# Two chained blocks on four 128 x 128 images: TensorE's products regrouped, two power operations joined, a group normalization moved

### What is the reference?

```python
def block0(u):                       # per pixel, over its channels
    t = ln(u, g0, b0)
    y1 = ln(t, g1, b1)
    t = t + (sigmoid(y1) * y1) @ W_out.T
    wht = ln(t, g2, b2) @ W_whiten.T
    k = square(relu(wht @ W_key.T))  # 512 hidden channels
    r = sigmoid(wht @ W_recep.T)
    return t + r * (k @ W_value.T)

def block1(u):                       # per pixel
    q, k, v = Wq @ u, Wk @ u, Wv @ u # 64 channels each
    num = exp(B) @ (exp(k) * v)
    den = exp(B) @ exp(k)
    return Wm @ (q * num / den)

x = x + 2 * block0(gn(x))
x = x + block1(gn(x))
```

### What does the change do?

On TensorE, a step no longer begins with the value products 1 and 2 in a row: each of the four value products now stands alone between transposes, keys and the gate, and the keys stay in pairs. On ScalarE the four u copies go ahead of Silu, and the fourth relu goes to the end. On GpSimd, the powers for the first and the third layer norm, 128x4 each, become one of 128x8 over adjacent buffers. On VectorE the third norm's moments come behind the first norm's statistics, and the group norm parts and some additions change places. Around block 1, a new function `enter` does the biases (for the last two images) and the first key projection ahead, the first denominator is issued one pair earlier, and the group norm of image 3 goes in among the first pairs of the last stretch instead of ahead of them; work of the resumed pipeline moves into the halted stretches. The load of the second image starts once the first image has landed.

```diff
-        def run(step, layer_1):
...
+        def run(step, enter, layer_1):
 
             for g in range(ALL + LAG):
+                if g == ALL + LAG - 1:
+                    enter(IMAGES - LAST, LAST, ALL + LAG)
                 step(g)
                 if starts_layer_1(g):
+                    enter(g // TILES - 1, 1, g)
                     layer_1(g // TILES - 1, 1, g)
             layer_1(IMAGES - LAST, LAST, ALL + LAG)
...
+            sp.wait_ge(first_loaded[FIRST - 1], 16)
             load(1, 0)
...
-                if not behind:
-                    values(n5, 1)
-                    values(n5, 2)
                 if on(g, 1):
                     if behind:
-                        pe.wait_ge(ys_ready, pairs_done * 2 - 1)
+                        pe.wait_ge(ys_ready, pairs_done * 2 - 3)
                     wait(pe, gx_ready, n1 + 1)
                     wait(pe, u_ready, n1)
                     transpose_pieces(bank[0], gx).then_inc(pix_done, 1)
                 if not behind:
+                    values(n5, 1)
+                if on(g, 3):
+                    wait(pe, tanh_ready, n5 + 1)
+                    wait(pe, t1_ready, n3 + 1)
+                    transpose_pieces(bank[6], t1).then_inc(tback_done, 1)
+                if not behind:
                     keys(n4, 0)
                     keys(n4, 1)
-                values(n5, 3)
+                    values(n5, 2)
                 if on(g, 2):
                     wait(pe, silu_ready, n2)
                     if behind:
-                        pe.wait_ge(ys_ready, pairs_done * 2)
+                        pe.wait_ge(ys_ready, pairs_done * 2 - 2)
                     if norm_at(g, 1):
                         small_free(*norm_at(g, 1))
                     wait(pe, normed_ready[1], n2 + 1)
                     transpose_pieces(bank[1], normed[1]).then_inc(back_done[1], 1)
-                if on(g, 3):
-                    wait(pe, tanh_ready, n5 + 1)
-                    wait(pe, t1_ready, n3 + 1)
-                    transpose_pieces(bank[6], t1).then_inc(tback_done, 1)
+                values(n5, 3)
                 keys(n4, 2)
                 keys(n4, 3)
                 if on(g, 2):
+                    if behind:
+                        pe.wait_ge(ys_ready, pairs_done * 2)
                     wait(pe, t1_ready, n2)
                     wait(pe, silu_ready, n2 + 1)
                     if n2 == 0:
@@ -381,14 +394,40 @@
                 if on(g, 4):
                     wait(pe, acc_ready, n3 + 1)
                     product(bank[6][:, :], piece(HJ)).then_inc(r_done, 1)
-                if norm_at(g, 0):
-                    group_norm(*norm_at(g, 0))
-                if not starts_layer_1(g):
-                    values(n4, 0)
                 if on(g, 3):
                     wait(pe, z_lo_ready, n3)
                     wait(pe, normed_ready[2], n3 + 1)
                     transpose_pieces(bank[7], normed[2]).then_inc(back_done[2], 1)
+                if not starts_layer_1(g):
+                    values(n4, 0)
+                if norm_at(g, 0):
+                    group_norm(*norm_at(g, 0))
+
...
+            def enter(b, images, g):
+
+                pe.wait_ge(gn_dve, (norms_before(b, 1) + 1) * GN_DVE)
+                pe.wait_ge(qkv_ready, b + 1)
+                if images > 1:
+                    wait(pe, t1_ready, g - 1)
+                    biases(q_bank, b)
+                wait(pe, relu_ready, g - 3, HJ)
+                project(k_bank, 1, b, 0, False).then_inc(kb_done, 1)
...
 
-                    if p == 0:
-                        pe.wait_ge(qkv_ready, b + 1)
...
-                        project(k_bank, 1, p, False).then_inc(kb_done, 1)
+                        if p > 0:
+                            need(swap_ready, p)
+                            project(k_bank, 1, b, p, False).then_inc(kb_done, 1)
                         need(v_ready, p)
-                        project(v_bank, 2, p, True).then_inc(vb_done, 1)
+                        project(v_bank, 2, b, p, True).then_inc(vb_done, 1)
                     if p == 0:
-                        wait(pe, t1_ready, g - 1)
-                        biases(q_bank, b)
-                        if images > 1:
-                            wait(pe, silu_ready, ALL)
-                            group_norm(b + 1, 1)
+                        if images == 1:
+                            wait(pe, t1_ready, g - 1)
+                            biases(q_bank, b)
+                        wait(pe, z_lo_ready, g - 2)
+                        denominator(0)
                     if pair_on(p, 1, pairs):
-                        if p == 1:
-                            wait(pe, z_lo_ready, g - 2)
-                        need(e_ready, p)
-                        need(rec_ready, p - 1)
-                        mix(den_bank, e[(p - 1) % 2], False).then_inc(den_done, 1)
+                        if p > 1:
...
@@ -466,15 +491,21 @@
                         need(ratio_ready, p - 2)
                         need(ev_ready, p)
                         mix(num_bank[(p - 1) % 2], ev_swap, True).then_inc(num_done, 1)
+                    if p == 1 and images > 1:
+                        wait(pe, silu_ready, ALL)
+                        group_norm(b + 1, 1)
                     if p == 2:
                         pe.wait_ge(bias_ready, b + 1)
-                        if images > 1:
-                            pe.wait_ge(gn_dve, (norms_before(b + 1, 1) + 1) * GN_DVE)
-                            biases(bank[1], b + 1)
                     if p == 3:
                         wait(pe, u_ready, g)
                         wait(pe, silu_ready, g - 1)
-                        pe.wait_ge(bias_ready, b + images)
+                        if images > 1:
+                            small_free(b + 1, 1)
+                    if p == 4 and images > 1:
+                        need(ys_ready, 2, 2)
+                        pe.wait_ge(gn_dve, (norms_before(b + 1, 1) + 1) * GN_DVE)
+                        biases(bank[1], b + 1)
...
+                    elif more:
+                        last_product(p - 3, (bank[7], bank[2]))
+                        need(swap_ready, PAIRS)
+                        keys(g - 3, 0)
+                        need(v_ready, PAIRS)
+                        keys(g - 3, 1)
...
-                if on(g, 2):
-                    wait(act, w_done, n2)
-                    wait(act, back_done[1], n2 + 1)
-                    f(s[:, :], bank[1][:, :], ACT.Silu, bias=b1, scale=g1).then_inc(silu_ready, 1)
...
+                if on(g, 2):
+                    wait(act, w_done, n2)
+                    wait(act, back_done[1], n2 + 1)
+                    f(s[:, :], bank[1][:, :], ACT.Silu, bias=b1, scale=g1).then_inc(silu_ready, 1)
                 if not behind_layer_1(g):
                     norm(2, n3)
                 if norm_at(g, 2) and norm_at(g, 2)[1]:
                     scale_weights(norm_at(g, 2)[0])
                 relu(n4, 2)
-                relu(n4, 3)
+                if on(g, 0) and not starts_layer_1(g):
+                    input_affine(g)
                 if on(g, 3):
-                    wait(act, r_done, n3)
+                    wait(act, k_done, n3, HJ)
                     wait(act, back_done[2], n3 + 1)
                     f(z_hi[:, :], bank[7][:, :], ACT.Copy).then_inc(z_hi_ready, 1)
-                if on(g, 0) and not starts_layer_1(g):
-                    input_affine(g)
                 if on(g, 4):
                     wait(act, ff_ready, n4)
                     wait(act, r_done, n4 + 1)
                     f(th[:, :], bank[6][:, :], ACT.Tanh, bias=half_bias_r[:, :], scale=0.5).then_inc(tanh_ready, 1)
+                relu(n4, 3)
+
+            def enter(b, images, g):
+
+                f(warm[:, :], vec[:, 0:1], ACT.Exp)
...
+            def powers(third, first):
+
+                has_third, has_first = 0 <= third < ALL, 0 <= first < ALL
+                if has_third:
+                    wait(pool, normed_ready[2], third)
+                    wait(pool, moment_ready[2], third + 1)
+                if has_first:
+                    wait(pool, u_ready, first)
+                    wait(pool, moment_ready[0], first + 1)
+                if has_third and has_first:
+                    tt(rstd_20[:, :], moment_20[:, 1::2], minus_half[:, :], ALU.pow).then_inc(rstd_ready[0], 1)
+                elif has_first:
+                    tt(rstd[0], moment[0][:, 1::2], minus_half[:, 0:PIECES], ALU.pow).then_inc(rstd_ready[0], 1)
+                elif has_third:
+                    tt(rstd[2], moment[2][:, 1::2], minus_half[:, 0:PIECES], ALU.pow).then_inc(rstd_ready[2], 1)
+
...
+            def third_shift(n, alone):
+
+                if 0 <= n < ALL:
+                    negate(2)
+                    wait(pool, minus_ready[2], n + 1)
+                    if alone:
+                        wait(pool, rstd_ready[2], alone_before(n) + 1)
+                    else:
```

(157 more changed lines are left out.)

65 lines of the change are left out of this document (33 added, 32 removed).

### Where does the old version spend its time?

How to read it: one execution, slowest core, us unless ns; L and a number is a source line. 1 busy time by engine, 2 the same in 40 slices (tenths; PEclk the granted TensorE clock), 3 DMA queues, 4 the chain that set the end, 5 groups by cost and what they waited for, 6 DMA issues and landing times.

```text
span 1672.9 us, 28754 instructions
## 1 busy us (share of the span) xinstructions
PE 1589.5 (95%) x7630; PEld 962.0 (58%) x7630; DVE 1454.1 (87%) x4711; ACT 1441.7 (86%) x2971; POOL 1402.5 (84%) x1747
## 2 busy tenths in 40 slices
PE   1799999999999999999899999999999999999997
PEld 1576667666226667666423667666666676652221
DVE  6699999888898999988798999998888888858996
ACT  2799999999778999989877999999999999967775
POOL 1699999998678999989777999999999999966776
PEclk9999999999999999999999999999999999999999
DMA  8300000000252000000035000000000000001323
GB/s 311 120 1 1 1 1 1 1 1 1 88 221 95 1 1 1 2 1 1 1 151 228 25 1 2 1 1 1 2 1 1 1 1 1 1 1 51 127 101 126
DMA packets 12494, 70.12 MB, mean 42 GB/s; under 512 B 1584, under 2 KB 2992, under 8 KB 5168
## 3 DMA queue, kind: packets, MB, share of 16 engines
q1 hardware_dynamic: 10368, 67.11, 10.2%
q10 hardware_dynamic: 1968, 1.19, 0.2%
HBM read 34.74 MB, written 33.55 MB: 41 GB/s over the span
## 4 chain that ended last, share of the span: by engine, by line
PE 35%; POOL 27%; ACT 23%; issue 7%; DVE 5%; DMA 1%; SPq 0%; POOLq 0%; ACTq 0%; DVEq 0%
PE bank L281 19%; POOL kk L669 10%; ACT normed L544 8%; PE bank L338 7%; POOL rstd L681 7%; ACT kk L565 6%; ACT u L584 5%; ACT s L578 4%; POOL t_even L704 4%; POOL t_odd L704 4%; PE bank L285 3%; PE bank L327 2%; PE bank L328 2%; PE bank L329 2%; DVE rec L910 2%
## 5 line engine op out<-in xcount | busy, mean ns | idle before, releaser
L338 PE MATMUL bank<-kk,value_t 128*128 128x512 f32 x1024 | 525.9, 612 | 5.7 <-POOL kk L669 4.6
L669 POOL TENSOR_TENSOR kk<-kk 128x512 f32<-128x512 f32 x512 | 527.0, 1040 | 4.6 <-ACT kk L565 4.2
L681 POOL TENSOR_TENSOR rstd<-moment,minus_half 128x4 f32<-128x4 f32 x384 | 394.3, 1027 | 4.2 <-DVE moment L804 3.9
L565 ACT ACTIVATE kk<-bank,bias_kr 128x512 f32<-128x512 f32 x512 | 321.9, 682 | 3.4 <-PE bank L329 3.4
L327 PE MATMUL bank<-z_hi,wkr_hi 128*128 128x512 f32 x640 | 285.5, 446 | 0.0
L328 PE MATMUL bank<-z_hi,wkr_lo 128*128 128x512 f32 x640 | 252.8, 395 | 0.0
L329 PE MATMUL bank<-z_lo,wkr_hi 128*128 128x512 f32 x640 | 252.6, 395 | 0.0
L338 PEld LDWEIGHTS bank<-kk,value_t 128*128 128x128 f32 x1024 | 170.9, 188 | 129.1 <-POOL kk L669 101.9
L910 DVE RECIPROCAL rec<-bank 128x512 f32<-128x512 f32 x64 | 214.9, 3358 | 34.7 <-PE bank L281 34.2
L544 ACT ACTIVATE normed<-t,shift,rstd 128x128 f32<-128x128 f32 x512 | 212.4, 503 | 0.5 <-POOL shift L685 0.5
L285 PEld LDWEIGHTS bank<-cst,normed 128*128 128x128 f32 x1024 | 127.7, 142 | 145.6 <-issue 136.0
(11 more groups left out here) (92 smaller groups left out, 2985.8 us busy)
## 6 DMA issues: line engine op xcount, KB each, us to landing
out<-xs SPq DMA_DIRECT2D x32, 1024.0 KB, 3.9
xs<-x SPq DMA_DIRECT2D x24, 1024.0 KB, 4.6
xs<-x SPq DMA_DIRECT2D x16, 512.0 KB, 12.0
key_t<-w_key_t ACTq DMA_DIRECT2D x1, 256.0 KB, 7.9
value_t<-w_value_t ACTq DMA_DIRECT2D x1, 256.0 KB, 18.6
cst<-consts ACTq DMA_DIRECT2D x1, 135.5 KB, 10.7
row<-rows ACTq DMA_DIRECT2D x1, 128.0 KB, 3.6
qkv_t<-w_qkv_t ACTq DMA_DIRECT2D x1, 96.0 KB, 12.7
```

The lines of the kernel that those rows point to most:

```text
L338: mm(bank[5][:, :], value_t[:, piece(j)], kk[:, j * TILE:(j + 1) * TILE], start=(j == 0), stop=(j == HJ - 1)).then_inc(v_done, 1)
L565: f(kk[:, j * TILE:(j + 1) * TILE], bank[3 + j % 2][:, :], ACT.Relu, bias=bias_kr[:, j:j + 1]).then_inc(relu_ready, 1)
L669: tt(k, k, k, ALU.mult).then_inc(k_ready, 1)
L681: tt(rstd[i][:, :], var, minus_half[:, :], ALU.pow).then_inc(rstd_ready[i], 1)
```

### What were the times without the change?

| what | value |
| --- | --- |
| time, median of 3 runs | 1673.06 us (1672.33 to 1676.72) |
| the profiled execution: its own time, its span | 1674.78 us, 1672.9 us |
| PE (TensorE matmul) busy | 1589.5 us, 95% |
| DVE (VectorE) busy | 1454.1 us, 87% |
| ACT (ScalarE) busy | 1441.7 us, 86% |
| POOL (GpSimd) busy | 1402.5 us, 84% |
| mean granted TensorE clock | 0.993 of full speed |
| chain that ended last | PE 35%, POOL 27%, ACT 23%, issue 7%, DVE 5% |

### What was predicted before the run?

TensorE was taken to bound the step of block 0. Some 22 us from the steps and 11 us at the entries into block 1 made 33 us, so 1640 us, with a range from 1615 to 1666 us.

### What happened to the run time?

Change in run time: -1.6%.

The changed kernel takes 1645.76 us (median of 4 runs, 1644.86 to 1647.29) against 1672.69 us, a ratio of 0.9835 with a 95% interval of 0.9817 to 0.9853: 27 us faster.

What follows compares the result with a forecast made beforehand.

Steps and rivals of the forecast that it cites:

- its one hole of 0.18 us a step: Block 0, two value products in a row on TensorE: a 0.18 us wait for GpSimd's square, which the change removes.
- The shorter power: GpSimd in block 0: eight columns in about 1.67 us instead of 2.07 us, 0.40 us a step, no further gain.
- the loop of waits that feeds the squares: Block 0: waits ahead of GpSimd's squares, which 0.40 us less power work a step would loosen, without further gain.
- 11 us at the entries into block 1: Entries into block 1: 5 us at the last entry and some 3 us at each of two halted stretches, 11 us together.
- 3 us at each of the two halts: The two halted stretches around block 1: some 3 us to be saved at each.
- 5 us at the last entry: Last entry into block 1: 5 us won of VectorE's 5.79 us wait for the first denominator.
- 22 us for some 125 steps: Steps of block 0: about 0.18 us of TensorE's wait removed in each of some 125 steps, 22 us in all.
- The other side: Block 0: TensorE's output product waits for Silu behind u, costing 21 us, time 1683 us; chance of slower 0.11.

### Why the prediction came out right, and where its reasons did not

The main cause of the 27 us: before, the step of block 0 was held at 9.73 us by a loop of waits that TensorE has no part in. It runs from t0 (an addition on GpSimd) through three squares and the three powers on GpSimd to u, the four scaling copies on ScalarE, and on to the next t0. In 124 of 128 steps u starts 0.11 to 0.12 us behind the end of the last power, and t0 0.4 us later than GpSimd is free for it, since it waits for u. With the change the step takes 9.56 us, and TensorE has no idle time in it, while GpSimd waits 0.16 us for VectorE ahead of the joined power: the old loop no longer sets the step. That takes the shorter power and new orders together. With the whole change but the joined power the kernel took 1663.4 us, with u waiting for the second power again, and with the whole change 1645.8 us: the joined power is worth 17.6 us there. No part that was tried alone in the kernel before helps: the joined power alone took 1678.5 us, TensorE's new order alone 1765.9 us, u ahead of Silu alone 1756.0 us, all slower than the 1673 us of before, as each of them brings a new wait.

- *TensorE sets the pace, and its one hole of 0.18 us a step closes.* The size was right: 101 ordinary steps fell from 9.73 to 9.56 us, 17.4 us of the 28.4 us that the span lost, and TensorE has no visible hole left in one. The cause was not. The hole was read as a wait that regrouping removes; with the regrouping alone that wait is gone, and the gx transposes wait 0.68 us for ScalarE instead, in steps of 10.47 us. What failed is the step from "the one hole on the fullest engine" to "this order sets the step". The chain of waits of before closed a loop of 9.74 us from one t0 to the next, through GpSimd and ScalarE and not through TensorE, and that was not read. The square that TensorE waited for lies on that loop; the hole was its echo.
- *The shorter power is no further gain, since TensorE bounds the step.* Its length was right, 1.67 us forecast and 1.64 us measured. Alone it is a loss of 0.3%, since it waits 0.7 us for the later of two norms' moments. But within the change it carries about two thirds of the gain (17.6 of 27 us), as without it u waits 0.2 us in a step for the second power. That it loosens the loop of waits that feeds the squares was the right mechanism; it was priced at nothing because the loop was not held to be the limit.
- *11 us at the entries into block 1.* Mis-sized: of 3 us at each of the two halts and 5 us at the last entry, the halts gave 1.8 us in sum, and behind the last gx 2.4 us were lost. The 3 us a halt had been taken from no row. At the last entry the first denominator did come 4.6 us earlier, but the group norm of image 3 was put behind the second pair's products on TensorE, where it waits 2.58 us for VectorE, still at the first reciprocal; the clock then falls, and eight projections take 3.68 instead of 1.94 us. Before, the clock fell there too, one pair earlier, and the eight projections took 3.26 us. VectorE's idle time moved from the first reciprocal (5.79 us) to the second (5.69 us), which comes 2.2 us later than before. With the group norm's product one pair later the end of the kernel behind the last gx took 208.2 us, against 211.2 us before and 213.6 us with the change.
- *22 us for some 125 steps.* The 101 ordinary steps gave 17.4 us. The 20 irregular ones gave 11.6 us, 8.4 in the 16 steps around group norms and 3.2 in the first four, where 0.18 us a step would be 3.6 us. Of these 11.6 us, 6.0 us go when Silu is put back ahead of u. Together the steps gave 29.0 us, 7 more than forecast, and the entries -0.6 us, 11.6 less. That these two misses offset each other is luck: nothing in the prediction ties them.
- *The other side: Silu behind the u copies makes TensorE's output product wait.* With u ahead of Silu alone in the kernel before this does happen, and worse than priced: the output product waits 0.67 us and the step takes 10.46 us. In an ordinary step of the change it does not: Silu starts at 1099.41 us and lasts 0.80 us, and the output product starts at 1100.61 us with no idle time ahead of it.

What is open: which of the orders is needed for which loop. In the ordinary steps the order of Silu and u is not needed: with Silu back ahead of u they still take 9.56 us. TensorE's order cannot be taken back alone: with it put back the kernel took 2152.6 us, as VectorE's new order then waits for a transpose that comes late. VectorE's order and ScalarE's gx ahead of z_hi were not tried one by one. That gx must come earlier once its transposes lead the step is read from the wait of 0.68 us, and was not run.

### What carries over to other kernels?

In a pipeline over several engines that are all over 80% busy, look for the loop that closes in exactly one step in the chain of waits before naming a bound: a small wait on the fullest engine can be that loop's echo. Where two waits end within 0.1 us of each other the chain names only one of them, so compare the distances with a run in which one of them is gone. Such orders are one design: a part moved alone can cost 5% or more and still belong to a gain, so a part is judged by taking it out of the finished whole as well as by putting it in alone. Work that is moved off an idle stretch gains only if its inputs are ready where it is put, for an engine that works in order holds all behind it.

### What did the runs show of the hardware?

GpSimd's power on 128 partitions took 560 ns for one column, 1036 ns for four and 1636 ns for eight; an estimate from these three is about 150 ns a column above a base of some 0.4 us.

After TensorE had stood for 2.58 us, its granted clock was 0.50 (1.2 of 2.4 GHz) in the next four microseconds, and the same eight projections took 3.68 us instead of 1.94 us; with a wait of only 0.33 us there the clock stayed at 1.00. The Trainium skill, page "TensorE: Matmul & The Clock Gate", section "What's actually happening", says that the throttled clock is the default and that activity releases it; this trace agrees in so far as the lower of the two clocks was granted behind the stand, with 0.50.
